# Router work re-ordered on three engines, rows transposed inside the last down projection, and a 128-row pass for the half chunk

## The edit

`weights` (the normalised router weights, split into three bf16 parts) goes from DVE to POOL, which gets its start by `rt_go` and tells its end by `rt_w`. The last two `low_mid` of the last group go from POOL to DVE. `one_hot(0)` and `decode(0)` each come one step earlier on DVE, and the gather comes behind three `low_mid` on POOL instead of five. On TensorE the last `gate_up` comes behind `slots(0)`, and two transposes are put in between the matmuls of a `down` tile: `normalised` in that of group 6, `rows_t(0)` in that of group 7. The second pass of the half chunk takes 128 rows in every `down`, and its weights' low part is made for 128 rows.

```diff
-            def down(g, tiles=range(TT)):
+            def down(g, tiles=range(TT), chunks=range(-1, SJ - 1)):
...
-                pe.wait_ge(mid_l, (SJ - 1) * g + SJ - 1 - (1 if last_chunk else 0))
+                pe.wait_ge(mid_l, (SJ - 1) * g + SJ - 1 - (2 if last_chunk else 0))
+                if last_chunk:
+                    pe.wait_ge(last_l, 1)
...
-                    pe.matmul(gu[:, t, :], midh[0:REST, SJ - 1, cols], sd[0:REST, SJ - 1, 1, :],
-                              start=False, stop=False)
-                    for j in range(SJ - 1):
+                        pe.matmul(gu[:, t, :], midh[0:2 * REST, SJ - 1, cols], sd[0:2 * REST, SJ - 1, 1, :],
+                                  start=False, stop=False)
+                    for j in chunks:
...
             mixed_out(NG - 1, NG - 1)
-            down(NG - 2)
+            down(NG - 2, [0])
+            down(NG - 2, [1], range(-1, 2))
             normalised(NG - 1)
+            down(NG - 2, [1], range(2, SJ - 1))
             gate_up(NG - 1, 0)
...
-            for i in range(3, SJ):
-                gate_up(NG - 1, i)
+            gate_up(NG - 1, 3)
+            gate_up(NG - 1, 4)
...
             slots(0)
+            gate_up(NG - 1, 5)
             down(NG - 1, [0])
             slots(1)
-            down(NG - 1, [1])
+            down(NG - 1, [1], range(-1, 2))
             rows_t(0, 0)
+            down(NG - 1, [1], range(2, SJ - 1))
@@ gpsimd
             inverse_t(NG - 1)
+            def weights(i):
...
+                pool.wait_ge(rt_go, i + 1)
+                step(pool.tensor_tensor(w, scp[:, tiles, 0:E],
+                                        r_rec[:, tiles].unsqueeze(2).broadcast_to([P, width(tiles), E]), ALU.mult))
+                step(pool.tensor_copy(part(3), w))
+                step(pool.tensor_tensor(left, w, part(3), ALU.subtract))
+                step(pool.tensor_copy(part(4), left))
+                step(pool.tensor_tensor(w, left, part(4), ALU.subtract))
+                pool.tensor_copy(part(5), w).then_inc(rt_w, 1)
+
+            weights(0)
...
-            for i in range(1, SJ):
+            weights(1)
+            for i in range(1, SJ - 2):
                 low_mid(NG - 1, i)
             pool.wait_ge(xn_out, 16 * TT * NG)
             gather(0, 0)
@@ vector
-                        last = dve.tensor_tensor(sd[0:SK[j], j, 1, :], raw_down(piece)[0:SK[j], h, :],
-                                                 sd[0:SK[j], j, 0, :].bitcast(fp32), ALU.subtract)
+                        m = SK[j] if j < SJ - 1 else 2 * REST
+                        last = dve.tensor_tensor(sd[0:m, j, 1, :], raw_down(piece)[0:m, h, :],
+                                                 sd[0:m, j, 0, :].bitcast(fp32), ALU.subtract)
...
             choose(0)
             chunk_sum(NG - 2, [0])
-            weights(0)
             low_tokens(NG - 1)
             chunk_sum(NG - 2, [1])
...
             middle(NG - 1, 2)
-            weights(1)
             places()
+            dve.wait_ge(rt_w, 2)
             values(0, 2)
+            one_hot(0)
             middle(NG - 1, 3)
-            one_hot(0)
+            decode(0, 0)
             middle(NG - 1, 4)
-            decode(0, 0)
+            low_mid(NG - 1, 4)
             middle(NG - 1, 5)
             one_hot(1)
+            low_mid(NG - 1, 5)
```

More of the change, by code:

```diff
@@ L181, in xattn_moe_kernel @@
         wtmp = place("wtmp", [P, TE], fp32)
+        wrest = place("wrest", [P, TE], fp32)
         V = place("V", [P, TE, 6], bf16)
@@ L259, in xattn_moe_kernel @@
         rest_l = sem("rest_l")
+        last_l = sem("last_l")
         dn_mm, dn_ok = sem("dn_mm"), sem("dn_ok")
@@ L262, in xattn_moe_kernel @@
         rt_c = sem("rt_c")
+        rt_go, rt_step, rt_w = sem("rt_go"), sem("rt_step"), sem("rt_w")
         ew_h, ew_l, ed_h, ed_l = sem("ew_h"), sem("ew_l"), sem("ed_h"), sem("ed_l")
@@ L288, in xattn_moe_kernel, with by_tile, width @@
         ROUND = [slice(0, TT * (NG - 2)), slice(TT * (NG - 2), NT)]
+        def by_tile(t, tiles):
+            return t[:].rearrange("p (e n) -> p n e", n=NT)[:, tiles, :]
+        def width(tiles):
+            return tiles.stop - tiles.start
         block = es.enter_context(nc.Block())
@@ L541, in down @@
                     cols = slice(t * P, (t + 1) * P)
-                    pe.matmul(gu[:, t, :], midh[0:2 * REST, SJ - 1, cols], sd[0:2 * REST, SJ - 1, 0, :],
-                              start=True, stop=False)
-                    pe.matmul(gu[:, t, :], midh[0:REST, SJ - 1, cols], sd[0:REST, SJ - 1, 1, :],
-                              start=False, stop=False)
-                    for j in range(SJ - 1):
+                    if -1 in chunks:
+                        pe.matmul(gu[:, t, :], midh[0:2 * REST, SJ - 1, cols], sd[0:2 * REST, SJ - 1, 0, :],
+                                  start=True, stop=False)
+                        pe.matmul(gu[:, t, :], midh[0:2 * REST, SJ - 1, cols], sd[0:2 * REST, SJ - 1, 1, :],
+                                  start=False, stop=False)
+                    for j in chunks:
+                        if j < 0:
+                            continue
                         if last_chunk and t == 0 and j == SJ - 2:
                             pe.wait_ge(mid_h, SJ * g + SJ)
-                            pe.wait_ge(mid_l, (SJ - 1) * g + SJ - 1)
+                            pe.wait_ge(last_l, 2)
                         for a, b in PASSES:
@@ L553, in down @@
                                              start=False, stop=(j == SJ - 2 and (a, b) == PASSES[-1]))
-                    last.then_inc(dn_mm, 1)
+                    if SJ - 2 in chunks:
+                        last.then_inc(dn_mm, 1)
             def steps(g, prep, post, chunk):
@@ L1061, in _, with step @@
             inverse_t(NG - 1)
+            parts = [0]
+            def weights(i):
+                tiles = ROUND[i]
+                w, left = by_tile(wt, tiles), by_tile(wrest, tiles)
+                part = lambda c: V[:, :, c:c + 1].rearrange("p (e n) a -> p n (e a)", n=NT)[:, tiles, :]
+                def step(ins):
+                    parts[0] += 1
+                    ins.then_inc(rt_step, 1)
+                    pool.wait_ge(rt_step, parts[0])
+                pool.wait_ge(rt_go, i + 1)
[7 more added lines that the diff above has]
+            weights(0)
             pool.wait_ge(conv, H)
@@ L1242, in low_rest, with low_mid @@
                                   midh[0:REST, SJ - 1, :].bitcast(fp32), ALU.subtract).then_inc(rest_l, 1)
+            def low_mid(g, i):
+                j = ORDER[i]
+                dve.wait_ge(mid_h, SJ * g + i + 1)
+                wait(dve, dn_mm, TT * g)
+                dve.tensor_tensor(midl[:, j, :], mid[:, i % 2, :], midh[:, j, :].bitcast(fp32), ALU.subtract)\
+                    .then_inc(last_l, 1)
             def chunk_sum(g, tiles=range(TT)):
@@ L1248, in chunk_sum @@
                     dve.tensor_tensor(yo[:, t, :], gu[:, t, :], x1_tile(g, t), ALU.add).then_inc(dn_ok, 1)
[L1251 to L1255, removed]
             def scores(i):
@@ L1272, in start_round_one, with slot_columns @@
                 scores(0)
+            def slot_columns():
+                col = lambda c: V[:, :, c:c + 1].rearrange("p c a -> p (c a)")
+                dve.tensor_scalar(col(0), reset[:], 0.0, row_f[:, 1:2], ALU.mult, ALU.add)
+                dve.tensor_scalar(col(1), tok_i[:], row_f[:, 2:3], None, ALU.add)
+                link(dve.memset(col(2), 1.0))
             def softmax(i):
@@ L1296, in top @@
                     last = dve.match_replace(rep[:, t, :], top8[:, t, :], scp[:, t, :], -2.0)
-                link(dve.reciprocal(r_rec[:, tiles], r_sum[:, tiles]))
+                dve.reciprocal(r_rec[:, tiles], r_sum[:, tiles]).then_inc(rt_go, 1)
+                dve.wait_ge(rt_go, i + 1)
             def choose(i):
@@ L1302, in choose @@
                                        ALU.not_equal))
[L1304 to L1319, removed]
             def ranks():
@@ L1392, in steps @@
                         find(0)
+                        slot_columns()
             dve.memset(carrier_d[:], 0.0)
```

## What the kernel has to compute

```python
kv = jnp.einsum('bhil,bhjl->bijhl', k_, v_)                  # k, v = ctx; q = layernorm(x)
out = irfft(rfft(kv) * rfft(ssm_kernel))[..., :L] + kv * D   # B=8, 256 rows, L=512
x = x + einsum('bijhl,bhil->bjhl', out, q_)
xn = layernorm(x)                                            # T = 2048 tokens of 512
scores = softmax(xn @ gate_w.T); topk_w, topk_i = top_k(scores, 4)
topk_w = topk_w / (topk_w.sum(-1) + 1e-20)
# rank of every (token, expert) pair inside its expert gives its place, 256 places
xg = xn_padded[buf]
eout = (silu(xg @ w_gate) * (xg @ w_up)) @ w_down * wbuf     # 16 experts, I = 352
y[buf] += eout
shared = silu(xn @ sw_gate) * (xn @ sw_up) @ sw_down         # IS = 704
return x + y + shared
```

## Baseline

| | before |
|---|---|
| median of 3 | 683.53 us (683.26 to 684.47) |
| profiled execution | 682.73 us, span 680.9 us |
| PE busy | 609.8 us, 90% |
| DVE, POOL, ACT busy | 541.8, 436.5, 282.2 us |
| convolutions and shared expert, 310 to 355 us | PE busy 45.00 of 45.00, granted clock 1.00 |
| 375 to 395 us | PE busy 14.15 of 20.00, DVE 12.69, POOL 2.57, granted clock 0.91 |
| 395 to 420 us | PE busy 20.42 of 25.00, DVE 20.99, POOL 13.01, granted clock 0.99 |
| experts, 470 to 650 us | PE busy 169.11 of 180.00, granted clock 1.00 |

### One profiled run, no edit

How to read it: one execution, slowest core, us unless ns; L and a number is a source line. 1 busy time by engine, 2 the same in 40 slices (tenths; PEclk the granted TensorE clock), 3 DMA queues, 4 the chain that set the end, 5 groups by cost and what they waited for, 6 DMA issues and landing times.

```text
span 680.9 us, 14342 instructions
## 1 busy us (share of the span) xinstructions
PE 609.8 (90%) x4487; PEld 566.4 (83%) x4487; DVE 541.8 (80%) x1248; ACT 282.2 (41%) x503; POOL 436.5 (64%) x499
## 2 busy tenths in 40 slices
PE   2856999999999999999999788998989999999990
PEld 2856988989989989899897676888988888888980
DVE  5897978778778597787898588988888888888730
ACT  3424433333424234334332333455556555545630
POOL 4796877766667667666621136477777777776661
PEclk9978999999999999999999898998999999999996
DMA  6563514215124142131210517577667777766434
GB/s 165 183 166 136 186 58 115 76 64 155 64 77 139 44 136 66 62 92 62 81 44 1 186 30 251 187 194 222 195 204 196 223 225 221 205 194 189 105 44 50
DMA packets 50372, 90.12 MB, mean 132 GB/s; under 512 B 3920, under 2 KB 20304, under 8 KB 50336
## 3 DMA queue, kind: packets, MB, share of 16 engines
q1 hardware_dynamic: 43168, 72.89, 34.3%
q0 software_dynamic: 7168, 16.78, 11.8%
HBM read 72.71 MB, written 16.94 MB: 132 GB/s over the span
## 4 chain that ended last, share of the span: by engine, by line
PE 51%; issue 18%; DVE 15%; ACT 7%; POOL 4%; DMA 2%; DVEq 1%; ACTq 0%; SPq 0%; POOLq 0%
PE gu L527 14%; PE yb L464 14%; PE gu L552 7%; PE gu L656 5%; ACT ew L865 4%; PE mb L444 3%; PE mb L671 3%; DVE ew L1473 2%; DVE prod L1187 2%; PE yb L656 2%; DVE prod L1190 2%; DVE mid L1489 1%; DVE xgT L1481 1%; POOL midl L1009 1%; ACT ed L871 1%
## 5 line engine op out<-in xcount | busy, mean ns | idle before, releaser
L464 PE MATMUL yb<-kvh,toep 128*128 128x288 f32 x640 | 139.2, 304 | 10.2 <-DVE prod L1190 8.8
L527 PE MATMUL gu<-xT,sw 128*128 128x256 f32 (+2 forms) x1152 | 142.9, 282 | 4.5 <-issue 3.8
L1187 DVE TENSOR_TENSOR prod<-yb,qT 128x96 f32<-128x96 f32 (+11 forms) x288 | 112.9, 421 | 39.8 <-PE yb L464 38.7
L527 PEld LDWEIGHTS gu<-xT,sw 128*128 128x128 f32 (+2 forms) x1152 | 138.6, 181 | 5.1 <-issue 4.8
L1001 POOL TENSOR_TENSOR kvl<-kv,kvh 128x1152 fp32r<-128x1152 f32 x31 | 83.4, 2690 | 59.8 <-ACT kvh L753 59.7
L464 PEld LDWEIGHTS yb<-kvh,toep 128*128 128x128 f32 x640 | 108.4, 195 | 12.2 <-issue 9.3
L993 POOL TENSOR_TENSOR kv<-kT 128x256 f32 (+3 forms) x248 | 113.3, 496 | 0.0
L1473 DVE TENSOR_TENSOR ew<-raw_w,ew 128x704 fp32r<-128x704 f32 x64 | 108.5, 1700 | 4.6 <-ACT ew L865 4.6
L464 PE MATMUL yb<-kvl,toep 128*128 128x288 f32 x320 | 96.6, 302 | 0.0
L1190 DVE TENSOR_TENSOR prod<-yb,qT 128x96 f32<-128x96 f32 (+10 forms) x252 | 93.9, 392 | 0.0
L753 ACT ACTIVATE kvh<-kv 128x1152 fp32r<-128x1152 f32 x32 | 37.3, 1167 | 91.7 <-POOL kv L993 49.0
(11 more groups left out here) (170 smaller groups left out, 1078.5 us busy)
## 6 DMA issues: line engine op xcount, KB each, us to landing
toep<-toeplitz_taps SPq DMA_DIRECT2D x32, 512.0 KB, 3.6
raw_w<-in_L_ffn_w_gate_dram SPq DMA_DIRECT2D x16, 704.0 KB
raw_w<-in_L_ffn_w_up_dram SPq DMA_DIRECT2D x16, 704.0 KB
raw_d<-in_L_ffn_w_down_dram SPq DMA_DIRECT2D x16, 512.0 KB, 3.9
c_t<-in_ctx_dram SPq DMA_DIRECT2D x16, 256.0 KB, 4.4
x_t<-in_x_dram SPq DMA_DIRECT2D x16, 256.0 KB, 4.7
normalised_tokens<-xn SPq DMA_DIRECT2D x16, 256.0 KB, 3.0
out_dram<-yo SPq DMA_DIRECT2D x16, 256.0 KB, 2.8
```

Of the source, the lines that this page charges most:

```text
L464: last = pe.matmul(yb[:, lb, 0:PW], toep[s][:, a, d:d + P], rhs[:, s, m, :], start=(i == 0), stop=(i == len(steps) - 1))
L527: last = pe.matmul(gu[0:m, i % 2, u * GT:(u + 1) * GT], sw[:, c, a, col:col + m], xT[:, c, b, :], start=(c == 0 and (a, b) == PASSES[0]), ...
L1187: last = dve.tensor_tensor(prod[:, s, lo:hi, d * B:HD * B, d], yb[:, lo:hi, POFF[d]:POFF[d] + w], q[:, lo:hi, 0:w], ALU.mult)
```

## Timing with the edit

Run time went down by 1.6%.

The changed kernel takes 672.84 us (672.15 to 673.48, four runs) beside 684.00 us of the kernel before on the same chip (683.26 to 684.58). The ratio is 0.984, with a 95% interval of 0.9826 to 0.9855. The two profiled executions are 9.25 us apart (682.73 and 673.48 us, spans 680.9 and 671.7 us). The medians are 11.2 us apart. The other 2 us are spread between executions: the profiled one of the kernel before took less than all four timed ones, and that of the kernel after is the slowest of its four. So the traces can't place them.

The account below looks back on a forecast made before the run. TensorE was taken to bound the steady stage, and its waits the stretch from the last convolution to expert 0. 4.6 + 5.0 + 2.8 + 0.6 = 13.0 us, so 683.5 - 13.0 = 670.5 us, range 666.5 to 676.

Parts of the forecast that it names:

- The 64-row pass costs 0.38 us a tile; 12 tiles give 4.6 us: In `down`, groups 0 to 5: with 128 rows the 0.38 us excess goes in each of 12 tiles, saving 4.6 us.
- All of it would reach the end of the steady stage: In the steady stage TensorE never rests, so what it saves there, 4.6 us, shortens the kernel.
- The gate_up of the last group: 5.0 us: Before the last group's first gate_up: no idle, and full speed, with weights on POOL and transposes inside `down`; 5.0 us.
- the forecast's own two parts, 3.85 and 1.3 us: The last group's first gate_up: start moves from 382.55 to about 378.7, length falls from 4.31 to near 3.0 us.
- Gather, row transposes and expert 0: 2.8 us: Before expert 0: `decode` about 3.5 us earlier, so idle before `rows_t` and expert 0 shrinks; counted as 2.8 us.
- the gather lands during `down`: Before expert 0: with `decode` about 3.5 us earlier, the gathered rows arrive while the `down` matmuls still run.
- The slow start of expert 0: 0.6 us: At expert 0: a little of its slow start, 7.35 us against about 5.9 later, comes back; 0.6 us.
- The way to the other side: POOL takes 2.3 us a step: `weights(1)` on POOL, six slow steps, delays the last gate_up; 64-row pass not the cause: about 686 us; slower: 0.03.

## Review

### Why the prediction was right, and which of its steps failed

The kernel went from 684.00 to 672.84 us. The forecast was 670.5 us in a range of 666.5 to 676, made of four terms that sum to 13.0 us. **The main cause** of the gain is double. First, the half chunk's second matmul with 128 rows instead of 64: with that alone undone the kernel took 677.84 us, 5.0 us more. Second, the first gate_up of the last group starts sooner, because the router weights are made on POOL and the token transposes are done inside the `down` tile: with the weights back on DVE the kernel took 677.40 us, 4.6 us more, and with the transposes late 674.75 us, 1.9 us more. Up to the start of that gate_up the traces of these two give 2.3 and 1.8 us. The rest of the 4.6 us lies between the rank matmuls and expert 0: DVE had the second round of weights to do there (1.6 us), and a lower granted clock cost 1.2 us that no run ties to the edit. The latter stands in all three traces, so each of the three differences can hold about a microsecond of it.

- **The 64-row pass costs 0.38 us a tile; 12 tiles give 4.6 us.** Mechanism and size were right. A tile fell from 4.26 to 3.86 us, and between the first tile of group 0 and that of group 5 the new kernel gained 3.75 us over ten tiles. The page TensorEngine Tiling (Array Packing) of the Trainium skill says in Key Properties that changing the tiling mode drains TensorE, and it lists modes of 128, 64 and 32 rows; the trace fits that, with 0.20 us more on the 64-row matmul, 0.2 us on the 15 matmuls behind it, and nothing on pairs of 96 rows (0.63 us, as with 128), though no run separates such a drain from another cost of that shape. The two tiles of group 6 gave another 0.8 us, which the forecast didn't count.
- **All of it would reach the end of the steady stage.** This step failed in part: the lead fell from 4.3 us at group 5 to 3.5 us at the last sums, although group 5's own two tiles should have added 0.8. The same diff moved three constant columns ahead of a multiply on DVE, and TensorE then waited 1.1 us for that multiply. With the columns written later this stretch was 1.3 us shorter, although the total (672.67 us) didn't show it. The forecast read "TensorE never rests" for the stage and didn't look at what the diff put on DVE in its last group.
- **The gate_up of the last group: 5.0 us.** Measured 6.1 us, of which 0.8 are the two tiles of group 6. The idle ahead of it (3.83 us before, none now) and its length (4.31 to 2.97 us) changed as said; the forecast's own two parts, 3.85 and 1.3 us, add up to 5.2.
- **Gather, row transposes and expert 0: 2.8 us.** This step failed. From the rank matmuls to expert 0 it took 24.1 us before and 24.8 after. The row numbers came 2.8 us sooner against the rest (3.5 were forecast), but the step "the gather lands during `down`" was wrong: TensorE stopped in the middle of the last `down` tile and waited 3.64 us for the rows. The gather took 9.4 us from its second issue to landing instead of 3.9. The last gate_up releases the 2.1 MB load of expert 1's weights, and in the new order that load is issued 1 us before this second issue instead of 7 us. With the load held back until the rows had landed, the same gather took 5.4 us, so the load cost 4 us of it. And even so there was little to win: expert 0 then started 5.2 us sooner, expert 1 only 1.1 us sooner, as its own weights came later, and the kernel took 671.83 us, not clearly different. With everything in this stretch put back to the old order the kernel took 672.77 us, nearly the median of the changed one, with an interval of some 2.8 us to either side. Its trace has expert 0 36.7 us behind the first gate_up of the last group and expert 1 48.8 us, against 36.6 and 48.4. So the re-ordering between the rank matmuls and expert 0 is worth nothing that could be measured. The page DMA: Bandwidth & Descriptors of the Trainium skill says (Queues, rings and completion order) that each DMA engine takes turns between the queues that have work, packet by packet. The trace fits that but doesn't show the turns: the engines moved 396 GB/s from 400 to 404 us while the gather was waited for, and 70 GB/s in the same stretch with the load held back.
- **The slow start of expert 0: 0.6 us.** Its first two steps went from 7.35 to 5.87 us, but of these 1.5 us only 0.4 reached expert 1, which then waited 1.71 us for its split weights instead of 0.64. And the slow stretch had only moved: behind the new gap of 3.64 us the granted clock was 0.76 to 0.81 (404 to 412 us), and the row transposes took 1.97 us, where they took 1.03 without such a gap.
- **The way to the other side: POOL takes 2.3 us a step.** It didn't come to this: the six steps of the second round took 0.30 to 0.86 us each and were done at 387 us, ahead of their first use. But POOL's low parts of `mid`, which now come behind those steps, ran beside DVE's ranks, and two steps of these took 0.52 and 0.71 us instead of 0.30 each.

The forecast's sum is 1.8 us above the difference of the medians, and 3.8 above that of the profiled executions. By stretches the traces give 3.5 us up to the last sums (4.6 forecast), 6.1 for the gate_up (5.0), -0.7 up to expert 0 (2.8) and 0.4 up to expert 1 (0.6). So the time fell into the range because the range was wide enough to hold it without the failed term, and the two tiles of group 6, which were not in its sum, made up a part. That is luck and no support for the failed step.

What stays open: what the clock costs in each kernel, and when it falls. Seven of the eight kernels idled 1.86 to 1.88 us before the rank matmuls; five of them then ran the gate_up steps at the full clock, and two at 0.59 and 0.73 (388 to 392 us). The eighth idled 2.44 us and kept the full clock. With one trace of each, differences of 1 to 1.5 us between these kernels can come from that.

### What to carry to other kernels

In a chain of full matmuls look for one of another row count, compare the distance between starts, and pad it to the full rows if the data are there; here 64 rows cost time and 96 did not, so read the price from the trace first. Before counting on an earlier gather, ask what the same re-ordering starts beside it, and what the next consumer behind the gather waits for; if both the gather and a weight load must be in before the second unit, moving one ahead only moves the wait. Work taken out of one hot spot on an engine must not merely go earlier, where it may stand ahead of something that is waited for; and a gain at one mark has to be followed to the end, as the 1.3 us won by moving the columns were gone again by expert 1.

### What the runs showed of the hardware

- Two matmul shapes in one accumulation chain: the 64-row matmul took 0.43 us where 128 rows take 0.23, and the 15 matmuls behind it 3.60 instead of 3.40. Two matmuls of 96 rows took 0.63 us, no more than two of 128.
- An indirect gather of 256 rows of 2 KB landed 3.9 us after its second issue when a 2.1 MB load was mostly through, 5.4 us when it was alone but was issued beside a DVE one-hot, and 9.4 us when issued 1 us behind the load. Its issue on POOL took 2.92 us beside that one-hot (2.29 us on DVE) and 1.00 to 1.72 us otherwise. The page SBUF — State Buffer of the Trainium skill says (Who interferes with whom) that a DVE instruction with two SBUF inputs contends with a GpSimd instruction that reads SBUF. The one-hot has two such inputs, and POOL's subtraction for the low part of `mid` took 2.27 us beside it and 0.74 otherwise, which agrees. The 2.92 us fit it too, as the gather reads its row numbers from SBUF, but no run separates that reading from the writing of the descriptors.
- TensorE at a lowered clock costs nothing where it would have waited: two gate_up of 7.43 us at a granted clock of 0.59 ended 0.3 us before DVE's one-hot, for which TensorE had to wait.
